# Neighbour values per graph, made by pairs of half-wide products, so that one 128-deep product per graph mixes both triangles

### What does this kernel compute?

```python
upper, lower = (j > i), (j < i)
u = h @ h.T / sqrt(D);  a = softmax(u);  delta = a * adjacency
attn = delta / (delta.sum(-1) + 1e-10)
hl = h @ wl.T + b_l;  hs = h @ ws.T + b_s;  hr = h @ wr.T + b_r
ctx = (attn * upper) @ hl + diag(attn) * hs + (attn * lower) @ hr
o = relu(layernorm(ctx) * g + beta)      # twice; then the feed-forward block
```

### What does the change do?

Values of neighbours are now laid out by graph and no longer by kind: PSUM bank 0 holds graph 0 (UP values of its 64 nodes on partitions 0 to 63, LOW values of the same nodes on 64 to 127), bank 1 holds graph 1. Each is made by 18 products whose stationary operand is 64 columns wide, in pairs: the same nodes against the UP weights into the lower half, against the LOW weights into the upper half. SELF values stay 9 full products. One 128-deep product per graph and part then mixes both triangles, and the transposed attention needs one mask. The bias rows and masks are set up to fit that layout. Core of the diff:

```diff
-        attT = [sb(f"attT{i}", [P, 2, 2, P], f16) for i in range(LAYERS)]
+        attT = [sb(f"attT{i}", [P, 2, P], f16) for i in range(LAYERS)]
...
-                    pe.matmul(bank[kind][:, 0:D], ones[strip, :], bias_h[strip, layer, :], start=True,
-                              stop=False)
+                    pe.matmul(bank[n][:, 0:D], (ones if n == SELF else halves)[strip, :], bias_h[strip, layer, :],
+                              start=True, stop=False)
...
-            def values(layer, kind, t, products=range(3 * KC)):
+            def neighbours(layer, graph, t):
 
                 if not t.back(1).exists():
-                    pe.wait_ge(gcn_lo[layer], kind + 1)
+                    pe.wait_ge(gcn_lo[layer], 2)
+                cols = slice(NODES * graph, NODES * (graph + 1))
+                for n in range(3 * KC):
+                    c, (a, b) = n // 3, parts[n % 3]
+                    for kind in (UP, LOW):
+                        last = pe.matmul(bank[graph][NODES * kind:NODES * (kind + 1), 0:D],
+                                         hT[layer][:, a, c, cols], wg[:, layer, b, kind, c, :],
+                                         start=False, stop=(n == 3 * KC - 1))
+                last.then_inc(valued[layer], 1)
+
+            def own(layer, t, products=range(3 * KC)):
...
-                    last = pe.matmul(bank[kind][:, 0:D], hT[layer][:, a, c, :], wg[:, layer, b, kind, c, :],
+                    last = pe.matmul(bank[2][:, 0:D], hT[layer][:, a, c, :], wg[:, layer, b, SELF, c, :],
                                      start=False, stop=(n == 3 * KC - 1))
...
-                dst = bank[3 if layer == 0 else 1][:, 0:D]
-                for kind in (UP, LOW):
-                    for a, b in parts:
-                        last = pe.matmul(dst, attT[layer][:, kind, a, :], hv[layer][:, kind, b, :],
-                                         start=(kind == UP and (a, b) == (HI, HI)),
-                                         stop=(kind == LOW and a == LO))
+                dst = bank[3 if layer == 0 else 1]
+                for a, b in parts:
+                    for graph in GRAPHS:
+                        rows = slice(NODES * graph, NODES * (graph + 1))
+                        last = pe.matmul(dst[rows, 0:D], attT[layer][:, a, rows], hv[layer][:, graph, b, :],
+                                         start=((a, b) == (HI, HI)), stop=(a == LO))
                 last.then_inc(mixed[layer], 1)
...
-                dve.tensor_tensor(attT[layer][:, :, :, :],
-                                  attT_ps.unsqueeze(1).broadcast_to([P, 2, 2, P]),
-                                  mask[:, :, :].unsqueeze(2).broadcast_to([P, 2, 2, P]),
+                dve.tensor_tensor(attT[layer][:, :, :], attT_ps, mask[:, :].unsqueeze(1).broadcast_to([P, 2, P]),
                                   ALU.mult).then_inc(att_done[layer], 1)
```

More of the change, by code:

```diff
@@ L39 @@
 UP, LOW, SELF = range(3)
+GRAPHS = range(2)
 HI, LO = range(2)
@@ L99, in build @@
         bias_h = sb("bias_h", [P, LAYERS, D], f16)
-        pick = sb("pick", [P, 2], f32)
+        pick = sb("pick", [P, 4], f32)
         win = sb("win", [P, KC, 2 * HID], bf16)
@@ L109, in build @@
         eye = sb("eye", [P, NODES], f32)
-        mask = sb("mask", [P, 2, P], f16)
+        mask = sb("mask", [P, P], f16)
+        halves = sb("halves", [P, P], f16)
         m_half = sb("m_half", [P, 1], f32)
@@ L188, in build @@
         pick_done = sem("pick_done")
+        halves_done = sem("halves_done")
         bias_hi = sem("bias_hi")
@@ L291, in _ @@
             sp.wait_ge(bias_zero, 1)
-            for kind in range(3):
-                sp.dma_start(bias_f[STRIP * kind:STRIP * (kind + 1), :, :].rearrange("p l n -> p (l n)"),
-                             b_gcn[kind].partition_broadcast(STRIP)).then_inc(bias_in, 16)
+            for first, kind in ((0, UP), (2, LOW), (STRIP, UP), (STRIP + 2, LOW), (2 * STRIP, SELF)):
+                sp.dma_start(bias_f[first:first + 2, :, :].rearrange("p l n -> p (l n)"),
+                             b_gcn[kind].partition_broadcast(2)).then_inc(bias_in, 16)
             load(Tile(0, 1, tiles))
@@ L331, in _ @@
             pool.memset(eye[:, :], 0.0).then_inc(const_done, 1)
-            pool.memset(mask[:, :, :], 1.0).then_inc(const_done, 1)
+            pool.memset(mask[:, :], 1.0).then_inc(const_done, 1)
             pool.wait_ge(const_done, 5)
@@ L337, in _ @@
                                pattern=[[-1, NODES]], channel_multiplier=1).then_inc(const_done, 1)
[L339 to L345, removed]
+            pool.affine_select(out=mask[:, :], in_=mask[:, :], compare_op=ALU.is_gt, fill=0.0, base=0,
+                               pattern=[[0, 2], [-1, NODES]], channel_multiplier=1).then_inc(const_done, 1)
+            pool.wait_ge(const_done, 8)
             pool.affine_select(out=eye[:, :], in_=eye[:, :], compare_op=ALU.not_equal, fill=1.0,
@@ L348, in _ @@
                                channel_multiplier=1).then_inc(const_done, 1)
[L349 to L352, removed]
+            pool.affine_select(out=mask[:, :], in_=mask[:, :], compare_op=ALU.is_gt, fill=0.0, base=NODES,
+                               pattern=[[0, 2], [1, NODES]], channel_multiplier=-1).then_inc(const_done, 1)
             def gcn_top(layer):
@@ L488, in prepare @@
                     ffn_total(1)
-            pool.wait_ge(const_done, 12)
+            pool.wait_ge(const_done, 10)
             steps(pool, step, prepare)
@@ L507, in gcn_high @@
                         act.wait_ge(bias_hi, 2 * layer + 1)
-                        act.wait_ge(pick_done, 2)
+                        act.wait_ge(pick_done, 4)
                         act.activation(bias_t[:, layer, 1, :], bias_t[:, layer, 0, :], ACT.Copy,
@@ L534, in ffn_finish, with strip_ones @@
                                bias=-ROUND).then_inc((win_done, wout_done)[n], 1)
+            def strip_ones():
+                act.wait_ge(pick_done, 4)
+                for half in range(2):
+                    act.activation(halves[:, NODES * half:NODES * (half + 1)], ones[:, 0:NODES], ACT.Copy,
+                                   scale=pick[:, 2 + half:3 + half]).then_inc(halves_done, 1)
             def first_hi(t):
@@ L555, in exp, with value_hi @@
                                scale=score_scale, accum_out=s[:, 2:3]).then_inc(exped[layer], 1)
-            def value_hi(layer, kind, t):
-                act.wait_ge(valued[layer], t.count(3, kind + 1))
+            def value_hi(layer, graph, t):
+                act.wait_ge(valued[layer], t.count(3, graph + 1))
                 if t.back(1).exists():
                     act.wait_ge(mixed[layer], t.back(1).count())
-                act.activation(hv[layer][:, kind, HI, :], bank[kind][:, 0:D],
+                act.activation(hv[layer][:, graph, HI, :], bank[graph][:, 0:D],
                                ACT.Copy).then_inc(val_hi[layer], 1)
@@ L632, in step @@
                 on(a, exp, 0)
-                on(a, value_hi, 0, UP)
+                on(a, value_hi, 0, 0)
                 on(n, first_hi)
-                on(a, value_hi, 0, LOW)
+                on(a, value_hi, 0, 1)
                 on(c, relu_out)
@@ L650, in step @@
                 on(b, exp, 1)
-                on(b, value_hi, 1, UP)
+                on(b, value_hi, 1, 0)
                 if t.is_first(1):
@@ L657, in step @@
                 on(c, quant_round)
-                on(b, value_hi, 1, LOW)
+                on(b, value_hi, 1, 1)
                 on(c, evacuate_qT)
@@ L676, in prepare @@
                 if s == 0:
+                    strip_ones()
                     gcn_high(0)
@@ L688, in _ @@
         def _(pe):
-            pe.wait_ge(const_done, 12)
+            pe.wait_ge(const_done, 10)
             parts = ((HI, HI), (HI, LO), (LO, HI))
@@ L722, in scores, with biases @@
                 last.then_inc(scored[layer], 1)
-            def biases(layer, kinds, t):
-                for kind in kinds:
+            def biases(layer, groups, t):
+                for n in groups:
                     if layer == 0:
-                        wait_first(pe, *((val_lo[1], t.back(2), 2, 1), (val_lo[0], t.back(1), 2, 1)) if kind == UP
-                                   else ((cx_done[1], t.back(2), 1, 1), (val_lo[0], t.back(1), 2, 2)) if kind == LOW
+                        wait_first(pe, *((val_lo[1], t.back(2), 2, 1), (val_lo[0], t.back(1), 2, 1)) if n == 0
+                                   else ((cx_done[1], t.back(2), 1, 1), (val_lo[0], t.back(1), 2, 2)) if n == 1
                                    else ((self_done[1], t.back(2), 1, 1), (self_done[0], t.back(1), 1, 1)))
                     else:
-                        wait_first(pe, *((val_lo[0], t.back(-1), 2, 1), (val_lo[1], t.back(1), 2, 1)) if kind == UP
-                                   else ((val_lo[0], t.back(-1), 2, 2), (cx_done[1], t.back(1), 1, 1)) if kind == LOW
```

(64 more changed lines are left out.)

### What does the profiler show before the change?

How to read it: one execution, slowest core, us unless ns; L and a number is a source line. 1 busy time by engine, 2 the same in 40 slices (tenths; PEclk the granted TensorE clock), 3 DMA queues, 4 the chain that set the end, 5 groups by cost and what they waited for, 6 DMA issues and landing times.

```text
span 1374.2 us, 32826 instructions
## 1 busy us (share of the span) xinstructions
PE 1190.4 (87%) x9920; PEld 685.6 (50%) x9920; DVE 1210.6 (88%) x3756; ACT 811.5 (59%) x1567; POOL 958.8 (70%) x1749
## 2 busy tenths in 40 slices
PE   3555899999999999999999999999999999999984
PEld 1223555555555555555555555555555555555542
DVE  6455999999999999999999999999999999999974
ACT  2454666656656665666566556655666566656653
POOL 2244777777777777777777777777777777777763
PEclk9778999999999999999999999999999999999996
DMA  8000000000000000000000000000000000000000
GB/s 320 1 8 7 26 14 26 27 26 12 25 25 25 12 25 25 21 17 25 25 17 21 25 25 12 25 25 25 12 25 25 25 12 25 25 25 13 20 12 18
DMA packets 29562, 37.84 MB, mean 28 GB/s; under 512 B 11504, under 2 KB 28016, under 8 KB 29264
## 3 DMA queue, kind: packets, MB, share of 16 engines
q1 hardware_dynamic: 29520, 37.34, 8.4%
HBM read 24.74 MB, written 12.58 MB: 27 GB/s over the span
## 4 chain that ended last, share of the span: by engine, by line
POOL 50%; issue 26%; DVE 17%; PE 3%; ACT 3%; DVEq 1%; POOLq 1%; ACTq 0%
POOL co L410 8%; POOL cg L407 7%; POOL yg L431 5%; POOL sm L383 4%; POOL x L420 4%; POOL sm L369 4%; POOL sc L369 4%; POOL hrow L415 3%; DVE cx L1011 3%; POOL hrow L379 2%; POOL sy L369 2%; POOL s L369 2%; POOL keep L383 2%; POOL sm L401 1%; DVE sy L1094 1%
## 5 line engine op out<-in xcount | busy, mean ns | idle before, releaser
L748 PE MATMUL bank<-wg,hT 128*128 128x384 f16 x3456 | 621.6, 329 | 0.0
L748 PEld LDWEIGHTS bank<-wg,hT 128*128 128x128 f16 x3456 | 319.2, 98 | 220.3 <-issue 40.2
L431 POOL TENSOR_TENSOR yg<-y,gout 128x512 f32<-128x512 f32 x128 | 165.6, 1294 | 8.0 <-DVE y L1083 8.0
L768 PE MATMUL bank<-hv,attT 128*128 128x384 f16 x768 | 147.7, 329 | 1.9 <-DVE attT L1003 1.9
L410 POOL TENSOR_TENSOR co<-cg,lnb 128x384 f32<-128x384 f32 x128 | 139.2, 1087 | 10.0
L554 ACT ACTIVATE ex<-small,sm 128x64 f32<-128x64 f32 x128 | 39.9, 312 | 179.5 <-DVE sm L954 178.1
L547 ACT ACTIVATE hT<-turn 128x768 f16<-128x768 f16 x128 | 103.4, 808 | 70.3 <-PE turn L702 70.3
L756 PE MATMUL small<-ident,att 128*128 128x128 f16 x256 | 36.2, 223 | 124.2 <-DVE att L991 124.2
L996 DVE TENSOR_TENSOR hv<-bank,hv 128x384 f16<-128x384 f32 x256 | 140.8, 550 | 2.7 <-ACT hv L561 0.4
L369 POOL TENSOR_TENSOR sc<-sc,m_half 128x1 f32<-128x1 f32 x64 | 55.3, 865 | 123.9 <-DVE sc L1041 123.9
L407 POOL TENSOR_TENSOR cg<-cn,lnw 128x384 f32<-128x384 f32 x128 | 127.7, 998 | 6.0 <-DVE cn L1027 4.0
(11 more groups left out here) (120 smaller groups left out, 2681.1 us busy)
## 6 DMA issues: line engine op xcount, KB each, us to landing
xr<-x SPq DMA_DIRECT2D x64, 192.0 KB, 2.3
out<-res SPq DMA_DIRECT2D x64, 192.0 KB, 1.9
stage_gcn<-w_gcn SPq DMA_DIRECT2D x6, 576.0 KB, 6.7
stage_in<-w_in SPq DMA_DIRECT2D x1, 3072.0 KB, 16.1
adjr<-adj SPq DMA_DIRECT2D x64, 32.0 KB, 2.0
stage_gcn<-w_out SPq DMA_DIRECT2D x1, 1536.0 KB, 6.5
gout<-g_out SPq DMA_DIRECT2D x1, 512.0 KB, 9.9
lnw<-ln_w SPq DMA_DIRECT2D x1, 384.0 KB, 9.2
```

The lines of the kernel that those rows point to most:

```text
L431: pool.tensor_tensor(yg[:, cols], y[:, cols], gout[:, cols], ALU.mult).then_inc(yg_done, 1)
L748: last = pe.matmul(bank[kind][:, 0:D], hT[layer][:, a, c, :], wg[:, layer, b, kind, c, :], start=False, stop=(n == 3 * KC - 1))
L768: last = pe.matmul(dst, attT[layer][:, kind, a, :], hv[layer][:, kind, b, :], start=(kind == UP and (a, b) == (HI, HI)), stop=(kind == LOW ...
```

### How long did it take before?

| what | value |
|---|---|
| median of 3 runs | 1377.11 us |
| span of the profiled execution | 1374.2 us |
| TensorE (PE) busy | 1190.4 us, 87% |
| VectorE (DVE) busy | 1210.6 us, 88% |
| ScalarE (ACT) busy | 811.5 us, 59% |
| GpSimd (POOL) busy | 958.8 us, 70% |
| mean granted TensorE clock | 0.973 |
| chain that ended last, shares | POOL 50%, issue 26%, DVE 17%, PE 3%, ACT 3% |
| PE's idle time ahead of the attention transposes | 124.2 us, ended by DVE's attention |

### Did it help?

The kernel needs nearly the same time, 0.42% less.

The changed kernel takes 1370.73 us (median of 4 runs, 1369.94 to 1372.85) against 1377.4 us before (median of 4 runs): ratio 0.9958, 95% interval 0.9945 to 0.997. It is faster by 0.4%.

What follows compares the result with a forecast made beforehand. The prediction took a 19.7 us step bound by a ring through GpSimd, VectorE and short pieces of ScalarE and TensorE. Layer 1's copy gave 64 x 0.18 = 11.5 us, perhaps more from the mix: 1377 to about 1364 us, between 1346 and 1382.

Steps and rivals of the forecast that it cites:

- Layer 0's copy gains nothing: VectorE, layer 0's masked copy: 416 to an estimated 240 ns, saving lost in the 0.42 us wait for the gate's tanh.
- Layer 1's copy is followed by the scale that ScalarE awaits: VectorE, layer 1's masked copy, ahead of the maximum: 0.18 us gained per step, 64 x 0.18 = 11.5 us.
- The two half-wide products of a pair: TensorE, neighbour values: the halves run side by side, so the cost stays at 18 column passes.
- The strongest way to a slower kernel: TensorE: 40 ns more per 384-column pair gives some 1390 us; slower by over 0.2% had chance 0.18.
- The shorter mix: TensorE: mix from 1.14 to 0.65 us, some 0.35 us left per layer, mostly lengthening its wait, perhaps some gain.
- Nothing at the start: Prologue before the steady steps: the forecast sum held no term for it.

### Why was the prediction right in direction and too large?

The main cause of the outcome: one operation, the masked copy of layer 1's attention on VectorE, lies on the ring of operations, each waiting for the one before, that sets the step (the time from one tile's result to the next), and it became 133 ns shorter (416 to 283 ns). That takes the step from 19.74 to 19.60 us over some 57 full steps. With that copy alone put back to 512 columns in the changed kernel the step is 19.74 us again and the kernel takes 1379.84 us; with the copies alone cut to 256 columns in the kernel before (the lower triangle's weights left out, all products as they were), the step is 19.59 us and the kernel takes 1369.16 us. That gain is 57 x 0.133 = 7.6 us; a start that became 1.9 us longer takes back about a quarter of it. The remaining 5.7 us are near what the medians show, 1370.73 us against 1377.4, a gain of 6.7.

- *Layer 0's copy gains nothing, since its saving goes into the wait for the gate's tanh, which VectorE needs from ScalarE just behind it.* Right. That wait grew from 0.42 to 0.55 us, and with layer 0's copy at 512 columns again the step stays at 19.60 us and the kernel takes 1371.12 us, within the spread of the changed kernel's runs.
- *Layer 1's copy is followed by the scale that ScalarE awaits, and is worth its full length.* Right in the mechanism, wrong in size, and this is the step that failed: 0.18 us times 64 steps, 11.5 us of the forecast gain of about 13. The forecast took 240 ns for 256 columns, not far from proportional to the columns. The measured 283 and 416 ns give 0.52 ns per column and some 150 ns that do not shrink, so a saving of 0.133 us. And only some 57 of the 64 steps run at the full steady pace; 57 x 0.133 = 7.6 us. In the profiled executions those steps became 6.5 us shorter in all, since the changed kernel had a lapse of some 1.5 us there and the kernel before one of some 0.3.
- *The two half-wide products of a pair, one for each column half, run side by side.* Right: 36 half-wide products take 3.12 us and 18 full ones took 3.10. The strongest way to a slower kernel, a dearer pair, did not come about. TensorE comes to bound the kernel when the halves are issued apart: with nine upper products and then nine lower ones the kernel takes 1410.12 us (one run), and TensorE is busy without a gap.
- *The shorter mix, the products of attention and values, mostly lengthens TensorE's wait, with perhaps some more gain.* The first part is right, the second is not. TensorE lost about 26 us of busy time, while its waits grew: ahead of the attention transposes from 124.2 to 130.6 us in all, and for ScalarE's rounded values ahead of layer 1's transposes from 7.5 to 20.7. The kernel before with narrow copies and the full-length mix has the step of the change, 19.59 us.
- *Nothing at the start.* This failed too: the sum had no term for it and gave no reason. The bias rows are loaded in five transfers of 6 KB in place of three of 96 KB; GpSimd's first all-reduce, on which the scaling of the weights hangs, starts at 18.72 us and not at 16.95, and the first result comes 1.93 us later. With the wide transfers put back in the changed kernel the all-reduce starts at 16.48 us and the first result comes at 146.57; with the small ones put into the kernel before they come at 19.01 and 150.61 (one run each). The transfers are shown to be the cause; by what way they delay GpSimd is open.

### What carries over to other kernels?

A saving on an engine counts only where its operation is awaited on the ring that sets the step: of two equal copies, one was worth all that it saved and the other nothing, and the wait behind each of them told which before anything was run. Price a shorter operation from two sizes of the same form, not in proportion to its columns. Setup lines that a change edits on the way belong into the sum too: here they cost a quarter of what the steady part gained.

### What did the runs show of the hardware?

- Half-wide products of 384 columns that alternate between the two column halves start 80 ns apart; in runs of nine per half, 18 of them take 2.49 us in place of 1.65. Against 163 ns a product that is a saving of 0.61 to 0.62 us at each change of half, an estimate of some 3.7 products that run beside the other half. If each started only behind the one ahead of it in the list, at most one product's 0.16 us could be saved there; so by this working the first of one half start before the last of the other.
- With five bias transfers of 6 KB in place of three of 96 KB, five kernels have GpSimd's first all-reduce at 18.72 to 19.60 us; three kernels with the large ones have it at 16.48 to 17.10 us. The gap behind VectorE's last maximum, which the all-reduce waits for, is 4.6 to 5.7 us with the large transfers and 7.7 to 8.5 us with the small ones. The Trainium skill, "GPSIMD Engine Reference", Instruction dispatch, says that the first call to a freshly loaded kernel pays about 6 us that the profile does not show as an instruction; the gaps are of that order, but no run here shows what fills them.
- Once in the profiled execution of the changed kernel TensorE idled 2.0 us ahead of layer 0's transposes, longer than the usual 1.57 us, and its granted clock then fell to 0.57 for some 3 us, near the lower of its two levels (1.2 of 2.4 GHz). The two steps there took 19.96 and 20.82 us in place of 19.60, a lapse of some 1.5 us. The longer idle time alone does not bring the fall: with layer 0's copy wide again TensorE idled 2.00 us at the same place, the clock stayed at 1.00, and the steps took 19.96 and 19.60 us. The timeline row of the changed kernel, and its stretches (after the counts: granted clock, DMA share, GB/s):

```profile
305.98 0.28 PE L775 MATMUL small<-ident,att 128*128 128x128 f16 x2 [2.01 <-DVE att L1010]
```

```profile
300.00:306.00 6.00, 3.99 (x32) 2.14 (x29) 5.82 (x18) 3.24 (x8) 5.61 (x8) 1.00 0.00 0
306.00:309.20 3.20, 2.98 (x15) 1.27 (x18) 2.04 (x5) 1.50 (x2) 1.60 (x4) 0.57 0.43 133
```
